# A perceiver layer in float32: queries projected first, keys turned and split with their projection, parts loaded by DMA

## The chip, the cores and the metric

The kernel runs as one program on one core of a Trainium2 chip. Its measure is the device time of one execution in microseconds (us), the median of several runs; below it stands one execution that was recorded instruction by instruction. TensorE multiplies and turns matrices, VectorE and ScalarE drain its PSUM banks, GpSimd does small sums beside them, and SyncE (SP) issues the transfers. Each engine works through its own list in order and waits on semaphores that the others raise.

## The reference

One layer over 256 latent rows of 1024 and a context of 4096 rows: cross-attention, causal self-attention, and a feed-forward product with low-rank parts, each on normed rows and each added to x. The change touches the cross-attention alone:

```python
kv = jnp.concatenate([context, latents], axis=1)
q = (latents @ Wq).reshape(bsz, q_len, HEADS, HEAD_DIM).transpose(0, 2, 1, 3)
k = (kv @ Wk).reshape(bsz, kv_len, KV_HEADS, HEAD_DIM).transpose(0, 2, 1, 3)
v = (kv @ Wv).reshape(bsz, kv_len, KV_HEADS, HEAD_DIM).transpose(0, 2, 1, 3)
q = rms_norm(q, q_norm_w)
k = rms_norm(k, k_norm_w)
qg = q.reshape(bsz, KV_HEADS, groups, q_len, HEAD_DIM)
scores = jnp.einsum('bhgqd,bhkd->bhgqk', qg, k) * scale
probs = jax.nn.softmax(scores.astype(jnp.float32), axis=-1).astype(q.dtype)
out = jnp.einsum('bhgqk,bhkd->bhgqd', probs, v)
```

The latents are the layer-normed x. There are 32 query heads of 128 in 8 groups of 4; a group shares one head of keys and values over 4352 rows (4096 of context, 256 latent).

## The kernel before

**Products in two parts.** A float32 operand is split into a high part, the value as the engine's reduced type holds it, and a low part, what is left. A product is three passes, high with high, high with low and low with high (`PASSES`). So every operand has a step on ScalarE that writes the high part and a step on VectorE or GpSimd that subtracts for the low one.

**Projection** (`project_inputs`, L198). Rows come in 34 tiles of 128: 32 of context, then 2 of normed latents. A row tile is loaded, turned by 8 transposes on TensorE (`transposes`, L381), split on ScalarE (`high`, L500) and VectorE (`low`, L608), and multiplied with Wk and then Wv (`product`, L392, 48 matmuls each). Keys are squared on ScalarE (L508), summed on VectorE (L615, L618), raised to -1/2 on GpSimd (L363) and scaled on VectorE (L625); keys and values are then stored to DRAM as float32 rows. The weights' 16 pieces of 512 KB are loaded and split during the first tile (L494, L603). The loop runs over pairs of tiles; the transposes of the next tile stand between the products.

**Queries** come last in that function: 8 blocks of 512 columns of Wq, four heads each. A block is four pieces of 512 KB, split on ScalarE (L548) and VectorE (L666), 48 products (L443), the same norm chain (L675), 8 transposes (L456), a split with the norm weights (L557, L682) and two stores of 512 KB. In between, the first group's keys are loaded and turned (`turn_keys`, L466, L564, L692).

**Cross-attention** (`cross_attention`, L724). An outer loop over the 8 groups (`body(j)`, the first and the last written out, six in a hardware loop) runs over 4 heads and, in each, over 17 steps of two key tiles. A step turns two tiles of probabilities (L953), does the next head's score products for its share of the 9 key chunks (`unit`, L941), and weighs values (`weigh_values`, L966). ScalarE takes exponentials and the high part of the probabilities (L1032, L1040), VectorE drains scores and writes the low part (L1099, L1112). Near the end of a head the row sums are spread by one product (L979). In the third head of each group but the last, the next group's keys are turned between the steps (`turn_keys`, L929), through one PSUM bank, with a split on ScalarE (L1024) and VectorE (L1085) before the next chunk may be turned; the values are split by GpSimd in the fourth (L897, L903). Keys and values of the next group are loaded whole at the start of a group, by SP, which waits in the order of its list.

`Shared` holds the buffers and semaphores that both functions use; they lie where the projection's weights were.

## Time and profile before

| | us |
|---|---|
| median of 3 runs | 2322.45 (2322.0 to 2324.46) |
| profiled execution, first to last instruction (its span) | 2319.2 |
| TensorE products busy | 2215.4 |
| TensorE weight loads busy | 1919.8 |
| VectorE busy | 1169.4 |
| ScalarE busy | 1049.5 |
| GpSimd busy | 316.3 |

No other time of the profiled execution is given than its span. Matmuls overlap each other, so TensorE's busy time says where it had work and not how fast it went. By stages: the first tile to about 43 us, the other tiles to 788.5, the queries to about 900, the first group's scores to 920.9, the steps of the cross-attention with the output projection behind them to some 2120, self-attention and the feed-forward part to the end. The profile's slices give the granted clock of TensorE as full, or nearly, in all of them.

### The profile page before, as it was taken

The page shows a single profiled execution, that of the slowest core. Times are in us where ns is not written, and L with a number is a line of the kernel's source. Part 1 is how long each engine was busy: PE and PEld are TensorE (multiplying, and loading weights), DVE is VectorE, ACT ScalarE, POOL GpSimd, SP SyncE. Part 2 cuts the span into 40 slices and gives each one's busy share as a digit, 9 for nine tenths or more (in the row PEclk, how much of TensorE's full clock was granted, in tenths as well). Part 3 has the DMA queues.
Part 4 walks back from the last instruction along what each step waited for, and adds up shares of the span by engine and source line. Part 5 has one row for each costly group of instructions (what it writes and reads, how often), then busy time and mean ns, then how long its engine had stood idle before and what let it go on. Part 6 is the DMA issues. An engine that isn't in the chain of part 4 may idle for free. (4 is left out here: it accounts for less than half of the span.)

```text
span 2319.2 us, 36903 instructions
## 1 busy us (share of the span) xinstructions
PE 2215.4 (96%) x12966; PEld 1919.8 (83%) x12966; DVE 1169.4 (50%) x2420; ACT 1049.5 (45%) x2243; POOL 316.3 (14%) x379
## 2 busy tenths in 40 slices
PE   7999999999999997999999999898999999998789
PEld 6888888888888776999989889898998999876567
DVE  4211111111111276777767767676676777644654
ACT  4111111111111254676756757576676767743543
POOL 0000000000000012022040401304013040000100
PEclk9999999999999998999999999999999999999899
DMA  6212222221211484102020020200202000385242
GB/s 218 82 56 80 63 72 63 72 76 60 81 61 49 148 288 177 49 15 96 15 93 19 11 97 19 88 20 21 87 20 93 15 15 10 107 288 178 76 67 91
DMA packets 138125, 187.74 MB, mean 81 GB/s; under 512 B 23617, under 2 KB 103745, under 8 KB 135905
## 3 DMA queue, kind: packets, MB, share of 16 engines
q1 hardware_dynamic: 137952, 185.54, 24.0%
q8 instruction: 97, 1.59, 0.3%
q14 instruction: 76, 0.61, 0.1%
HBM read 132.04 MB, written 53.48 MB: 80 GB/s over the span
## 5 line engine op out<-in xcount | busy, mean ns | idle before, releaser
L1112 DVE TENSOR_TENSOR probsT_part<-psum,probsT_part 128x512 fp32r<-128x512 f32 x544 | 375.9, 691 | 310.7 <-ACT probsT_part L1040 309.8
L966 PE MATMUL psum<-probsT_part,values_part 128*128 128x256 f32 x3264 | 499.0, 289 | 9.3 <-DVE probsT_part L1112 9.3
L941 PE MATMUL psum<-keysT_part,queries 128*128 128x512 f32 (+1 forms) x1728 | 489.8, 408 | 13.2 <-issue 9.2
L966 PEld LDWEIGHTS psum<-probsT_part,values_part 128*128 128x128 f32 x3264 | 451.1, 190 | 51.3 <-DVE probsT_part L1112 15.1
L1040 ACT ACTIVATE probsT_part<-psum 128x512 fp32r<-128x512 f32 x544 | 325.1, 598 | 347.3 <-PE psum L953 347.3
L1032 ACT ACTIVATE scores<-scores,minus_max 128x512 f32<-128x512 f32 (+1 forms) x576 | 398.8, 693 | 0.0
L392 PE MATMUL psum<-wk_part,key_rowsT_part 128*128 128x512 f32 x1632 | 380.7, 392 | 2.1 <-DVE k_out L625 1.2
L392 PE MATMUL psum<-wv_part,key_rowsT_part 128*128 128x512 f32 x1632 | 376.9, 390 | 2.7 <-DVE wv_part L603 2.7
L1099 DVE TENSOR_SCALAR_CACHE_REDUCE scores<-psum 128x512 f32<-128x512 f32 (+1 forms) x576 | 364.7, 653 | 17.8 <-PE psum L941 17.8
L392 PEld LDWEIGHTS psum<-wv_part,key_rowsT_part 128*128 128x128 f32 x1632 | 305.9, 188 | 68.0 <-DVE wv_part L603 4.6
L392 PEld LDWEIGHTS psum<-wk_part,key_rowsT_part 128*128 128x128 f32 x1632 | 305.0, 189 | 64.8 <-issue 1.4
L953 PE MATMUL psum<-ident,scores 128*128 128x128 f32 x2176 | 329.4, 274 | 18.7 <-issue 15.7
L941 PEld LDWEIGHTS psum<-keysT_part,queries 128*128 128x128 f32 x1728 | 292.7, 194 | 51.4 <-issue 15.7
L953 PEld LDWEIGHTS psum<-ident,scores 128*128 128x128 f32 x2176 | 253.5, 141 | 19.8 <-issue 16.7
L615 DVE TENSOR_REDUCE rms_small<-squares 128x8 f32<-128x1024 f32 x42 | 51.2, 1220 | 327.0 <-ACT squares L508 326.7
L508 ACT ACTIVATE squares<-psum 128x1024 f32<-128x1024 f32 x42 | 43.1, 1027 | 341.2 <-PE psum L392 324.8
L363 POOL TENSOR_TENSOR rms_small<-rms_small,minus_half 128x8 f32<-128x8 f32 x42 | 68.8, 1638 | 812.8 <-DVE rms_small L618 812.8
L514 ACT ACTIVATE v_out<-psum 128x1024 f32<-128x1024 f32 x34 | 34.9, 1026 | 318.7 <-PE psum L392 318.7
L608 DVE TENSOR_TENSOR key_rowsT_part<-psum,key_rowsT_part 128x1024 fp32r<-128x1024 f32 x34 | 41.7, 1225 | 236.6 <-ACT key_rowsT_part L500 236.5
L815 POOL TENSOR_TENSOR o_part<-o_full,ones 128x256 fp32r<-128x256 f32 x32 | 23.6, 736 | 849.5 <-DVE o_full L807 849.5
L1032 ACT ACTIVATION_READ_ACCUMULATOR scores<-scores,minus_max 128x1 f32 x576 | 111.1, 193 | 0.0
L903 POOL TENSOR_TENSOR values_part<-v_raw,values_part 128x256 fp32r<-128x256 f32 x136 | 100.2, 742 | 27.3 <-ACT values_part L1051 17.9
(159 smaller groups left out, 1693.9 us busy)
## 6 DMA issues: line engine op xcount, KB each, us to landing
k_scratch<-k_out SPq DMA_DIRECT2D x34, 512.0 KB, 2.9
v_scratch<-v_out SPq DMA_DIRECT2D x34, 512.0 KB, 3.2
k_raw<-k_scratch SPq DMA_DIRECT2D x8, 2176.0 KB, 9.3
v_raw<-v_scratch SPq DMA_DIRECT2D x8, 2176.0 KB, 13.7
key_rows<-in_ctx SPq DMA_DIRECT2D x32, 512.0 KB, 4.0
wo_raw<-in_Wo SPq DMA_DIRECT2D x16, 1024.0 KB, 7.0
w_raw<-in_Wq SPq DMA_DIRECT2D x20, 512.0 KB, 5.5
q_scratch<-q_part SPq DMA_DIRECT2D x16, 512.0 KB, 3.1
```

The lines of the kernel that those rows point to most:

```text
L363: eng.tensor_tensor(small[:, 2, :], small[:, 1, :], core.minus_half[:, :], ALU.pow).then_inc(s_rms, 1)
L392: mm = eng.matmul(ps[:, bank + half, :], rowsT[s][:, par, k, :], w_part[m][:, k, half * BANK:(half + 1) * BANK], start=(k == 0 and n == 0) ...
L508: eng.activation(square[:, :].rearrange("p (b n) -> p b n", n=BANK), ps[:, bank:bank + 2, :], ACT.Square).then_inc(s_sq, 1)
L615: eng.tensor_reduce(small[:, 0, :], square[:, :].rearrange("p (h d) -> p h d", d=DIM), AX.X, ALU.add).then_inc(s_sum, 1)
L903: eng.tensor_tensor(values[1][:, at, :], v_raw[:, at, :], values[0][:, at, :].bitcast(F32), ALU.subtract).then_inc(s_vlo, 1)
L941: mm = eng.matmul(ps[:, S_BANK + n % 3, 0:width], queries[:, m, s, (n % 2) * P:(n % 2 + 1) * P], keysT[k][:, at:at + width], start=(i == 0 ...
L953: mm = eng.transpose(ps[:, bank, k * ROWS + r * P:k * ROWS + (r + 1) * P], scores[:, m % 2, r, (2 * p + k) * P:(2 * p + k + 1) * P], core. ...
L966: mm = eng.matmul(ps[:, O_BANK + m % 2, 0:ROWS], values[s][:, 2 * p + k, :], probsT[v][:, (m + p) % 2, k, :], start=(p == 0 and k == 0 and ...
L1032: eng.activation(scores[:, m % 2, r, at:at + width], scores[:, m % 2, r, at:at + width], ACT.Exp, bias=minus_max[:, m % 2, r:r + 1], accum ...
L1040: eng.activation(probsT[0][:, (m + p) % 2, :, :], ps[:, T_BANK + (m + p) % 2, :].rearrange("p (k r) -> p k r", r=ROWS), ACT.Copy).then_inc ...
L1099: eng.tensor_scalar(scores[:, m % 2, r, at:at + width], ps[:, S_BANK + n % 3, 0:width], 1.0, None, ALU.mult, ALU.max, accum_out=unit_max[: ...
L1112: eng.tensor_tensor(probsT[1][:, (m + p) % 2, :, :], ps[:, T_BANK + (m + p) % 2, :].rearrange("p (k r) -> p k r", r=ROWS), probsT[0][:, (m ...
```

## The change

It touches three things.

**What arrives.** The context is handed over already turned and tiled (`ctxT`), and Wq in blocks whose piece lies in one run per partition (`WqB`). Both are laid out on the host before the launch; no value is changed. A context tile is then only split.

**The projection.** It begins with x: two loads, the layer norm on VectorE and GpSimd, 16 transposes, the split. Then come the 8 query blocks, with pieces 0 to 11 of Wk and Wv loaded and split beside blocks 0 to 5 (their low part on GpSimd) and pieces 12 to 15 behind the last. Then the 34 tiles, the two of latents first, written out without a loop: Wk products, Wv products, and 8 transposes of the tile's normed keys, which are split and stored as two turned parts; the values are split as they leave PSUM and stored as two parts. When all is stored, SP loads the first group's queries and its keys, chunk by chunk.

**The cross-attention.** Nothing is turned or split there but probabilities and outputs. `keysT` and the values are loaded as parts: nine key chunks per group, each when the last head of the group before has used the chunk, and five pieces of values, each when that head has weighed with them.

The diff, cut to its core:

```diff
-        self.keysT = [core.sbuf(f"keysT_part{n}", [P, KEYS], F32R, stack=stack) for n in range(2)]
-        self.k_raw = core.sbuf("k_raw", [P, KEY_TILES, DIM], stack=stack)
+        self.keysT = core.sbuf("keysT_parts", [P, 2, KEYS], F32R, stack=stack)
...
+    def load_keys(self, eng, k_scratch, j, c):
+        at, width = chunk_columns(c)
+        eng.dma_start(self.keysT[:, :, at:at + width].bitcast(F32),
+                      k_scratch[bass.ds(j, 1), :, :, at:at + width].rearrange("o p n k -> (o p) n k")
+                      ).then_inc(self.s_key[c], 16)
...
+    def later(c):
+
+        first = [HALVES * (c + 1) + 3] if c + 1 < BLOCKS else []
+        return first + [HALVES * (c + 2) + h for h in range(3)] if c + 2 < BLOCKS else first
...
+            def load_q_weights(n):
+                wait(eng, s_qwlo, n - 3)
+                c, h = n // HALVES, n % HALVES
+                eng.dma_start(q_raw(n).rearrange("p (k n) -> p k n", n=BANK),
+                              a["WqB"][:, c, 2 * h:2 * h + 2, :]).then_inc(s_wq[n % 4], 16)
...
+                w, k = a["Wk" if n < HID_TILES else "Wv"], n % HID_TILES
+                if n < EARLY:
+                    wait(eng, s_wlo, n - 1)
+                    loaded = s_w[n % 2]
+                else:
+                    eng.wait_ge(s_qwlo, PIECES - 4 + n - EARLY + 1)
+                    loaded = s_wl[n - EARLY]
+                eng.dma_start(w_raw(n), w[k * P:(k + 1) * P, :]).then_inc(loaded, 16)
...
+            def load_rows(u):
+                if u < 4:
+                    eng.wait_ge(s_wlo, EARLY - 2 + u - 1)
+                else:
+                    eng.wait_ge(s_xlo, u - 1)
+                eng.dma_start(rows[:, u % 2, :], ctx[:, key_tile(u), :]).then_inc(s_rows[u % 2], 16)
...
+            def store_k(u):
+                t = key_tile(u)
+                eng.wait_ge(s_klo, u + 1)
+                for n in range(2):
+                    eng.dma_start(k_scratch[:, :, n, t * P:(t + 1) * P].rearrange("h p k -> p h k"),
+                                  kT_out[:, u % 2, n, :].bitcast(F32).rearrange("p (h k) -> p h k", k=P)
+                                  ).then_inc(s_kst[u % 2], 16)
...
+            for t in range(ROW_TILES):
+                eng.dma_start(core.x[:, t, :], a["x"][0, t * P:(t + 1) * P, :]).then_inc(s_x[t], 16)
             eng.dma_start(core.ident[:, :], a["ident"]).then_inc(s_const, 16)
...
+            for n in range(4, EARLIEST):
+                load_q_weights(n)
+            for c in range(BLOCKS):
+                pieces = later(c)
+                for i, n in enumerate(pieces):
+                    load_q_weights(n)
+                    if i in (0, 2) and 2 * c + i // 2 < EARLY:
+                        load_weights(2 * c + i // 2)
+                if c > 0:
+                    store_q(c - 1)
+            for n in range(EARLY, 2 * HID_TILES):
+                load_weights(n)
+            load_rows(2)
+            load_rows(3)
+            store_q(BLOCKS - 1)
+            for u in range(TILES):
+                if u + 2 < TILES and u >= 2:
+                    load_rows(u + 2)
+                store_v(u)
+                store_k(u)
...
+                eng.wait_ge(s_kst[n], 16 * TILES)
+                eng.wait_ge(s_vst[n], 16 * TILES)
             for m in range(GROUP):
                 eng.dma_start(shared.queries[:, m, :, :].bitcast(F32), q_scratch[0, :, :, m, :]).then_inc(shared.s_q[m], 16)
-            for i in (Q_PAIRS - 2, Q_PAIRS - 1):
-                store_q(i, 0)
...
+            def low_weights(n):
+                eng.wait_ge(s_whi, n + 1)
+                eng.tensor_tensor(w_piece(1, n), w_raw(n), w_piece(0, n).bitcast(F32), ALU.subtract).then_inc(s_wlo, 1)
...
+            for c in range(BLOCKS):
+                scale(c)
+                for n in (2 * c, 2 * c + 1):
+                    if n < EARLY:
+                        low_weights(n)
+            for u in range(TILES):
+                scale(BLOCKS + u)
...
+            def q_product(c, h):
+                n = HALVES * c + h
+                eng.wait_ge(s_qwlo, n + 1)
...
+            def keys(u):
+                eng.wait_ge(s_xlo, u + 1)
+                wait(eng, s_krow, u - 1)
+                if u == 1:
+                    eng.wait_ge(s_qrow, BLOCKS)
+                for k in range(HID_TILES):
+                    if u == 0:
+                        eng.wait_ge(s_wlo, k + 1)
+                        if k == 5:
+                            q_transposes(BLOCKS - 1)
+                    mm = product(u, k_bank(u), wk_part, k)
+                mm.then_inc(s_k, 1)
...
+            def turn_keys(u):
+                eng.wait_ge(s_krow, u + 1)
+                wait(eng, s_klo, u)
+                for h in range(KV_HEADS):
+                    mm = eng.transpose(ps[:, KT_BANK + h // 4, (h % 4) * P:(h % 4 + 1) * P],
+                                       k_out[:, h * P:(h + 1) * P], core.ident[:, :])
+                mm.then_inc(s_kt, 1)
...
+            eng.wait_ge(s_xlo, ROW_TILES)
+            for c in range(BLOCKS):
+                wait(eng, s_qrow, c - 1)
+                for h in range(HALVES):
+                    q_product(c, h)
+                    if h == 2 and c > 0:
+                        q_transposes(c - 1)
+            for u in range(TILES):
+                keys(u)
+                values(u)
+                turn_keys(u)
...
+            for c in range(BLOCKS):
+                eng.wait_ge(s_qp, HALVES * (c + 1))
+                squares(q_bank(c), c)
+                for i, n in enumerate(later(c)):
+                    high_q_weights(n)
+                    if i in (0, 2) and 2 * c + i // 2 < EARLY:
+                        high_weights(2 * c + i // 2)
+                if c == BLOCKS - 1:
+                    for n in range(EARLY, 2 * HID_TILES):
+                        high_weights(n)
+                q_high(c)
+            for u in range(TILES):
+                if 2 <= u + 1 < TILES:
+                    high_rows(u + 1)
+                eng.wait_ge(s_k, u + 1)
+                squares(k_bank(u), BLOCKS + u)
+                high_values(u)
+                high_keys(u)
...
+            for c in range(BLOCKS):
+                q_norm(c)
+                for n in later(c):
+                    low_q_weights(n)
+                if c == BLOCKS - 1:
+                    for n in range(EARLY, 2 * HID_TILES):
+                        low_weights(n)
+                q_low(c)
+            for u in range(TILES):
+                if 2 <= u + 1 < TILES:
+                    low_rows(u + 1)
+                k_norm(u)
+                low_values(u)
+                low_keys(u)
...
+            def load_keys(j, c):
+
+                eng.wait_ge(s_qk, UNITS * (4 * j - 1) + 2 * c + 2)
+                shared.load_keys(eng, k_scratch, j, c)
+
+            def load_values(j, c):
+                at = slice(2 * PIECE * c, min(2 * PIECE * (c + 1), KEY_TILES))
+                wait(eng, s_pv, STEPS * (4 * j - 1) + min(PIECE * (c + 1), STEPS))
+                eng.dma_start(value_parts[:, :, at, :].bitcast(F32),
+                              v_scratch[bass.ds(j, 1), :, :, at, :].rearrange("o p n t d -> (o p) n t d")
+                              ).then_inc(s_val[c], 16)
...
-                    load_k(j + 1)
...
-                    load_v(j + 1)
                 for m in range(GROUP):
                     ending = m == GROUP - 1 and final(j)
+                    if m == GROUP - 1 and not final(j):
+                        for c in range(CHUNKS):
+                            load_keys(j + 1, c)
...
                 if not final(j):
+                    for c in range(V_PIECES):
+                        load_values(j + 1, c)
                     store(eng, j, GROUP - 1)
...
-            def turn_keys(j, c):
-
...
                     eng.wait_ge(s_q[m], 16 * (j + 1))
                 if m == 0 and n % 2 == 0:
-                    eng.wait_ge(s_klo, CHUNKS * j + n // 2 + 1)
...
                 eng.wait_ge(s_plo, index + 1)
-                if m == 0:
-                    eng.wait_ge(s_vlo, STEPS * j + p + 1)
+                if m == 0 and p % PIECE == 0:
+                    eng.wait_ge(s_val[p // PIECE], 16 * (j + 1))
...
+def in_tiles(ctx, Wq):
+
+    return {
+        "ctxT": ctx.reshape(CTX_TILES, P, HID_TILES, P).transpose(3, 0, 2, 1).reshape(P, CTX_TILES, HID),
+        "WqB": Wq.reshape(HID_TILES, P, HEADS * DIM // BANK, BANK).transpose(1, 2, 0, 3),
+    }
```

## Rows read from the trace of the kernel before

**Rows 1.** Windows: us, busy of PE, PEld, DVE, ACT, POOL; clock; DMA share; GB/s.
```profile
788.00:893.00 105.00, 100.32 (x478) 82.80 (x476) 67.45 (x73) 50.89 (x54) 11.46 (x7) 0.98 0.71 245
...
921.00:2030.00 1109.00, 1070.79 (x7450) 982.88 (x7450) 776.74 (x1918) 750.13 (x1792) 224.96 (x308) 0.98 0.13 47
```

**Rows 2.** Timeline of one tile on TensorE: start, us, engine, line, operation.
```profile
405.03 11.14 PE L392 MATMUL psum<-wk_part,key_rowsT_part 128*128 128x512 f32 x48
...
426.89 1.03 PE L381 MATMUL psum<-ident,key_rows 128*128 128x128 f32 x8
...
427.68 11.15 PE L392 MATMUL psum<-wk_part,key_rowsT_part 128*128 128x512 f32 x48
```

**Rows 3.** Timeline, TensorE in the cross-attention, the heads' mark L979.
```profile
985.50 0.60 PE L979 MATMUL psum<-inverse_sums_diagonal,ones 128*128 128x256 f32 x2
...
1022.01 0.60 PE L979 MATMUL psum<-inverse_sums_diagonal,ones 128*128 128x256 f32 x2
...
1054.47 0.60 PE L979 MATMUL psum<-inverse_sums_diagonal,ones 128*128 128x256 f32 x2
```

**Rows 4.** Timeline, TensorE behind the loop's jump back, idle time before in brackets.
```profile
1194.00 0.65 PE L953 MATMUL psum<-ident,scores 128*128 128x128 f32 x4 [2.96 <-issue]
```

**Rows 5.** DMA issues by line: count, KB each, median us to landing.
```profile
k_scratch<-k_out SPq DMA_DIRECT2D x34, 512.0 KB, 2.9
...
w_raw<-in_Wq SPq DMA_DIRECT2D x20, 512.0 KB, 5.5
```

**Rows 6.** Windows, columns as in group 1: ten us behind the cross-attention.
```profile
2050.00:2060.00 10.00, 8.78 (x39) 6.94 (x39) 5.31 (x5) 3.50 (x3) 0.00 (x0) 1.00 1.01 360
```

**Rows 7.** Timeline of one query block, all engines.
```profile
853.25 11.15 PE L443 MATMUL psum<-wk_part,key_rowsT_part 128*128 128x512 f32 x48
...
853.80 1.22 DVE L615 TENSOR_REDUCE rms_small<-squares 128x8 f32<-128x1024 f32 x1 [1.53 <-ACT squares L508]
...
857.06 1.23 DVE L675 TENSOR_TENSOR key_rows<-psum,rms_small 128x1024 f32<-128x1024 f32 x1 [1.84 <-POOL rms_small L363]
...
861.79 2.35 DVE L666 TENSOR_TENSOR wk_part<-k_out,wk_part 128x1024 fp32r<-128x1024 f32 x2
...
864.24 1.03 PE L456 MATMUL psum<-ident,key_rows 128*128 128x128 f32 x8
```

**Rows 8.** Timeline: the first transposes, and the layer norm's statistics of x.
```profile
4.53 1.97 PE L381 MATMUL psum<-ident,key_rows 128*128 128x128 f32 x8 [4.53 <-DMA ident<-in_ident]
...
67.90 1.28 DVE L90 BATCH_NORM_STATS2 ln_stats<-x_rows 128x6 f32<-128x512 f32 x2
...
71.32 0.56 POOL L114 TENSOR_TENSOR ln_mv<-ln_mv,minus_half 128x1 f32<-128x1 f32 x1 [1.08 <-DVE ln_mv L94]
```

**Rows 9.** Groups by line and shape: count, busy us, mean ns, idle before.
```profile
L608 DVE TENSOR_TENSOR key_rowsT_part<-psum,key_rowsT_part 128x1024 fp32r<-128x1024 f32 x34 | 41.7, 1225 | 236.6 <-ACT key_rowsT_part L500 236.5
...
L655 DVE TENSOR_SCALAR key_rows<-x_rows,ln_mv 128x1024 f32<-128x1024 f32 x2 | 1.5, 806 | 0.0
...
L1833 POOL TENSOR_TENSOR x_rows<-x_rows,f_bias 128x1024 f32<-128x1024 f32 x2 | 4.7, 2395 | 4.9 <-DMA f_bias<-in_bias 4.9
```

**Rows 10.** Timeline: from the projection into the cross-attention.
```profile
903.73 0.42 SPq L836 DMA_DIRECT2D v_raw<-v_scratch  x1
...
903.92 13.98 PE L941 MATMUL psum<-keysT_part,queries 128*128 128x512 f32 x54 [4.03 <-PEq L270]
...
920.86 1.09 PE L953 MATMUL psum<-ident,scores 128*128 128x128 f32 x8 [2.96 <-ACT scores L1032]
```

**Rows 11.** Timeline: GpSimd beside VectorE in the cross-attention.
```profile
1186.26 0.73 POOL L903 TENSOR_TENSOR values_part<-v_raw,values_part 128x256 fp32r<-128x256 f32 x1
...
1187.48 0.48 DVE L1125 TENSOR_SCALAR inverse_sums_diagonal<-ident,row_sum 128x128 f32<-128x128 f32 x2
...
1187.77 0.80 POOL L903 TENSOR_TENSOR values_part<-v_raw,values_part 128x256 fp32r<-128x256 f32 x1
```

**Rows 12.** Timeline, TensorE: a query block behind a stop.
```profile
816.35 12.71 PE L443 MATMUL psum<-wk_part,key_rowsT_part 128*128 128x512 f32 x48 [1.53 <-DVE wk_part L666]
```

More of the change, by code:

```diff
@@ L383, in transposes @@
                 mm.then_inc(s_t, 1)
-            def product(bank, par, w_part, ready):
-                for k in range(HID_TILES):
-                    if ready is not None:
-                        eng.wait_ge(s_wlo, ready + k + 1)
-                    for n, (s, m) in enumerate(PASSES):
-                        for half in range(2):
-                            mm = eng.matmul(ps[:, bank + half, :], rowsT[s][:, par, k, :],
-                                            w_part[m][:, k, half * BANK:(half + 1) * BANK],
-                                            start=(k == 0 and n == 0), stop=(k == HID_TILES - 1 and n == 2))
-                return mm
@@ L486, in _ @@
-            turn_keys(CHUNKS - 1)
-            q_transposes(i, 1)
+            def q_product(c, h):
+                n = HALVES * c + h
+                eng.wait_ge(s_qwlo, n + 1)
+                for i in range(2):
+                    k = 2 * h + i
+                    for t in range(ROW_TILES):
+                        for order, (s, m) in enumerate(PASSES):
+                            mm = eng.matmul(ps[:, q_bank(c) + t, :], rowsT[s][:, t, k, :],
+                                            q_piece(m, n)[:, i * BANK:(i + 1) * BANK],
+                                            start=(k == 0 and order == 0), stop=(k == HID_TILES - 1 and order == 2))
+                mm.then_inc(s_qp, 1)
@@ new lines, in product @@
+            def product(u, bank, w_part, k):
+                for order, (s, m) in enumerate(PASSES):
+                    for half in range(2):
+                        mm = eng.matmul(ps[:, bank + half, :], rowsT[s][:, u % 2, k, :],
+                                        w_part[m][:, k, half * BANK:(half + 1) * BANK],
+                                        start=(k == 0 and order == 0), stop=(k == HID_TILES - 1 and order == 2))
+                return mm
+            def keys(u):
[10 more added lines that the diff above has]
+                mm.then_inc(s_k, 1)
@@ new lines, in values @@
+            def values(u):
+                wait(eng, s_vlo, u)
+                if u == 0:
+                    eng.wait_ge(s_qlo, BLOCKS)
+                    eng.wait_ge(s_wlo, EARLY)
+                for k in range(HID_TILES):
+                    if u == 0 and k >= EARLY - HID_TILES:
+                        eng.wait_ge(s_wlate, HID_TILES + k - EARLY + 1)
+                    mm = product(u, V_BANK, wv_part, k)
+                mm.then_inc(s_v, 1)
+            def turn_keys(u):
[5 more added lines that the diff above has]
+                mm.then_inc(s_kt, 1)
@@ L1095, in drain_unit @@
                     wait(eng, s_pt, STEPS * (G - 1))
-                if isinstance(j, int) and (G, n) == (1, 0):
-                    for par in range(2):
-                        eng.wait_ge(shared.s_qst[par], 16 * KV_HEADS)
                 eng.tensor_scalar(scores[:, m % 2, r, at:at + width], ps[:, S_BANK + n % 3, 0:width], 1.0, None,
```

652 lines of the change are left out of this document (210 added, 442 removed).

## The prediction, made blind

> **What bounds the kernel now.** I read first the windows of the trace, stretch by stretch, then one tile, one query block and one group of heads in the order of time. In the cross-attention TensorE is busy 1070.79 of 1109 us and VectorE 776.74 [rows 1]: TensorE sets the pace, and what is taken off its queue comes off the time. The same holds for a tile of keys and values: 48 products with Wk, 48 with Wv and 8 transposes of the next context tile follow each other without a gap, 22.65 us from one Wk product to the next, of which the transposes take 0.79 (426.89 to 427.68) [rows 2]. The rows of L979 mark one point in each of the 32 query heads. From one to the next it is 32.46 us in a plain head and 36.51 in the third head of a group, in which the next group's keys are turned [rows 3]; of the 31 distances seven are 36.49 to 36.51, five are 39.47 to 41.50, where the loop over the groups jumps back, the last is 34.79, and the others 32.42 to 32.55. At the jump TensorE stands still for "issue", 2.96 us and then once more [rows 4]. That loop stays. The last chain of the page reaches only into the feed-forward part and says nothing of these stages; behind the cross-attention nothing changes.
>
> **The change: turning in the cross-attention.** Out go 272 key transposes, 34 in each group, with their two splits on ScalarE and VectorE, and GpSimd's splits of the values. Only what stood on TensorE counts: in the third head 36.51 - 32.46 = 4.05, the transposes (34 x 0.79 / 8 = 3.4) and the wait for the splits behind them. Seven groups turn keys inside this stage, so 7 x 4.05 = 28.4 us go. What is late next is the plain head's own 32.46, for which nothing else was in the way. The new waits are for loads. Chunk c of the next keys is issued when the last head's score products of that chunk are done, and is wanted one head, about 32 us, later; a piece of values is free when the last head has weighed with its four steps, and is wanted some 25 us after that. A load of 512 KB, the size of a key chunk, landed in 5.5 us [rows 5], so I cost these waits at nothing; SP, which waits in order, has the query load and the output stores behind them, and both are wanted later still. Were a chunk late, TensorE's queue would stand. At the five jumps back the last two pieces of values (1 MB and 0.25 MB) are now on the DMA engines just as TensorE refetches its code. Bounds: 0, and a doubled first stop, 5 x 2.96 = 14.8 us; I take +3, near nothing, because 1.25 MB at 360 GB/s [rows 6] are through in 3.5 us, most of it before the jump.
>
> **The change: context and keys in the projection.** 256 context transposes leave (32 x 0.79 = 25.3 us) and 34 sets of key transposes enter the same queue (26.9); the first group's turning (34 transposes) stood in the query stage and goes there too. A tile is again 96 products and one set of transposes, 22.65 us. The set waits for the tile's normed keys; the like chain of a query block ran from its last product, 0.79 before 853.25, to 858.29, 5.8 us [rows 7], and some 10.9 of Wv products lie between, so it hides. VectorE has five operations of 1.23 us and less a tile, ScalarE four of about that, in 22.65: hidden too. Stores double to four of 512 KB a tile, which with the load makes 2.6 MB in 22.65 us, 116 GB/s against 360 seen elsewhere [rows 6]. 34 x 22.65 = 770.1 us.
>
> **The change: the start.** Now x must land, be normed, turned and split before the first product, where before a context tile was turned at once, at 4.53 [rows 8]. Statistics of both tiles take 67.90 to 71.88, 4.0 us [rows 8]; a norming 0.81, transposes 1.97 a set at the start, the split 1.23 on VectorE and, as I take it, 1.1 on ScalarE, then the first weight piece, again 1.23 [rows 8, 9]. With gaps, and the second tile's norming beside the first's transposes: 4.5 + 4.0 + 0.9 + 2 x 1.97 + 1.1 + 1.3 + 1.3 = 17.0. Block 0 has 10.99 us of products [rows 7]; the first run slow, as the 1.97 against 0.79 shows, for which I add 1.7. Block 0 ends at 29.7.
>
> **The change: queries first, with the other weights beside them.** A block is 864.24 - 853.25 = 10.99 of products and 0.79 of transposes, 11.78 [rows 7]; seven more, 82.5. VectorE's chain in a block runs from 853.80 to 864.14, 10.34 us, so it has 1.4 to spare. New beside it, in blocks 0 to 5: two pieces of Wk or Wv a block, split high on ScalarE and low on GpSimd. GpSimd's 128x1024 subtraction is bounded by the like-sized addition, 2.395 us [rows 9]: 4.8 a block, hidden behind TensorE as long as the data come. SP issues in order: a piece of Wk waits for GpSimd's split of the piece two before it, and the Wq loads queue behind that. And the data must come: four pieces of Wq, two of the others and two stored halves are 8 x 0.524 = 4.19 MB a block. At the fullest ten microseconds I found in the trace, 360 GB/s [rows 6], that is 11.65 us; at the mean of the old query stage, 245 GB/s [rows 1], 17.1. I take 12.6: the need is near the best rate, while the old mean includes a start and an end with nothing to load; a Wq piece, 5.5 us to landing [rows 5], may take about 9 before VectorE runs out of work. So 6 x 0.8 = 4.8, bounds 0 and 6 x 5.3 = 32. The last transposes and the wait for the last split inside the first key tile: 1.6. End of the tiles: 29.7 + 82.5 + 4.8 + 1.6 + 770.1 = 888.7.
>
> **The change: the crossing.** The last tile must be turned, split (some 3.7 us) and stored, four times 512 KB at 2.9 to landing for one [rows 5], about 10.5; only then are queries and keys loaded, 13 issues of 0.42 [rows 10], and all engines meet when SP is through, at 16. The score products of the first head took 13.98, then 2.96 passed to the first transposes [rows 10]; without the values' split on ScalarE I take 2.2. Together 32.2, bounds 26 (loads land behind issue) and 40 (5.4 MB hold up the products). The steps start at 888.7 + 32.2 = 920.9, where they started at 920.86: the whole front comes out even.
>
> **The sum.** 0 - 28.4 + 3 = -25.4 on the span of 2319.2: 2293.8. The median of the runs shown is 3.25 above the span; with that kept, 2297.
>
> **The rivals.** *Two engines at one door.* VectorE's low splits of Wq and GpSimd's low splits of Wk read SBUF at the same time in blocks 0 to 5. The trace has a sign of it: GpSimd's L903, 0.73 alone, took 0.80 beside VectorE's two SBUF-only operations of L1125, while VectorE lost nothing [rows 11]. If each kind holds the other off for its length, VectorE waits 1.05 for the first subtraction of a block (it begins 1.35 us before VectorE is ready) and 2.4 for the second: 10.34 + 3.45 = 13.8 a block, 2.0 over, 12 in six blocks in place of 4.8: 2304; if both are waited out whole, 2312. Against it: 0.07 is little. The Trainium skill, page "SBUF — State Buffer", section "Who interferes with whom", says that a VectorE instruction with two SBUF inputs and a GpSimd instruction that reads SBUF hold a shared port against each other for a whole instruction; by that rule the time is this rival's, by the row alone it is the forecast's.
>
> *Code behind data.* The first stop at each jump doubles: +14.8 in place of +3, 2309. For it: the value loads fall on the jump. Against: they are over in about 4 us.
>
> *Starved queries (the other side).* Buffers come back only after VectorE and GpSimd, SP issues in order, and the loads keep to the old stage's mean, 245 GB/s: 17.1 us a block. TensorE, standing still in each, also runs slow after it, as a block in the old stage did, 12.71 for 11.15 after a stop of 1.53 [rows 12]: 5.3 + 1.6 = 6.9 over, six times, 41 in place of 4.8: 2333. From 17.0 us a block on, all included, the change is slower than before. Against: in the old stage blocks ran at 11.78 with 3.15 MB each, 267 GB/s, without a stop.
>
> *It does not do what it says.* The third head stays at 36.5 because something besides the turning holds it: 2325. Against: the plain heads.
>
> *Better.* No stop in the query stage and a crossing of 26: 2286.
>
> **How the numbers follow.** A difference under about 0.2%, 4.6 us, cannot be told from none here. Forecast 0.48 (its own range 2289 to 2306), one door 0.25, code 0.08, starved 0.08, not doing 0.03, better 0.08. All but the starved case and the one that does not do it are faster; two of these together could come to within 0.2%, for which I move 0.04: faster 0.85, same 0.07, slower 0.08. The range from 2284 to 2315 leaves out the starved case, the one that does not do it, and some tails.
>
> **What would show it.** Distances of 32.5 us between all heads but the jumps; tiles of 22.65; the first query product near 17; query blocks of 11.8 to 13, the idle time before them ended by VectorE (Wq low) with a late DMA behind it, or, in the rival, GpSimd's subtractions well over 2.4 us or VectorE's over 1.22 beside them; the first steps of the cross-attention near 921. The forecast is wrong if blocks take over 15 us, if score products wait for keys, or if the jumps cost over 11 us each.

## The result and the profile after

The changed kernel takes 2298.43 us (median of four runs, 2296.02 to 2300.74) beside 2323.45 for the kernel before (2322.0 to 2325.24): a ratio of 0.988, interval 0.987 to 0.990. The forecast was 2297, the range 2284 to 2315. The execution profiled after has a span of 2299.0 and took 2300.74, the longest of its four. Against the profiled span of before that is 20.2 less, against medians 25.0; the ledger below goes by spans.

Stage by stage, each row the time at which a stage ends:

| | forecast | after | difference of the stage |
|---|---|---|---|
| first query product | 17.0 | 15.75 | -1.3 |
| first key product | 117.0 | 119.68 | +3.9 |
| end of the first tile | 141.3 | 149.06 | +5.1 |
| end of the last tile's turning | 888.7 | 896.84 | +0.4 |
| first step of the cross-attention | 920.9 | 934.88 | +5.8 |
| last head's mark L913 (L979 before) | 25.4 less than before from the first step on | 35.1 less | -9.7 |

So the median came close to the forecast through two errors of opposite sign. The front of the kernel, forecast even, came out 14.0 us later than before (934.88 against 920.86 in [rows 10]); the cross-attention gained 9.7 more than forecast. Behind it nothing moved (289.2 us before, 290.0 after).

The windows of after; columns as in [rows 1], whose last line answers to the last one here:

```profile
64.00:104.00 40.00, 36.89 (x168) 29.36 (x168) 34.65 (x28) 24.54 (x24) 20.35 (x9) 1.00 0.92 310
...
120.00:150.00 30.00, 27.26 (x116) 22.12 (x115) 11.83 (x13) 8.60 (x9) 3.27 (x2) 0.89 0.47 175
150.00:897.00 747.00, 747.00 (x3429) 621.14 (x3428) 199.73 (x197) 127.49 (x131) 53.99 (x33) 1.00 0.40 114
897.00:935.00 38.00, 13.59 (x56) 11.02 (x56) 14.19 (x39) 2.88 (x7) 0.00 (x0) 0.73 0.88 302
...
935.00:2009.00 1074.00, 1041.49 (x7212) 959.13 (x7213) 738.62 (x1855) 716.93 (x1729) 45.76 (x62) 0.98 0.25 80
```

The tiles are as forecast: TensorE is busy in all of 747.00 us and the stores are hidden at 114 GB/s. The other three windows of the front hold the idle time. The timeline of TensorE after, through the query stage into the second tile (L426 turns a query block, L437 and L445 are products of queries and of keys or values):

```profile
49.19 1.03 PE L426 MATMUL psum<-ident,k_out 128*128 128x128 f32 x8
...
62.38 1.03 PE L426 MATMUL psum<-ident,k_out 128*128 128x128 f32 x8
...
75.82 1.03 PE L426 MATMUL psum<-ident,k_out 128*128 128x128 f32 x8
...
116.06 1.04 PE L426 MATMUL psum<-ident,k_out 128*128 128x128 f32 x8
...
119.68 6.97 PE L445 MATMUL psum<-wk_part,key_rowsT_part 128*128 128x512 f32 x30
...
134.36 14.07 PE L445 MATMUL psum<-wv_part,key_rowsT_part 128*128 128x512 f32 x48 [2.74 <-DVE kT_out_parts L612]
...
149.06 11.15 PE L445 MATMUL psum<-wk_part,key_rowsT_part 128*128 128x512 f32 x48
```

The distances between the turnings of the query blocks, from 49.19 to 116.06, are 13.19 and 13.44 (the first three lines), then 12.94, 13.43 and 13.87, 13.4 in the mean; only the one ahead of them is 11.78. The first value product starts after a stop of 2.74 and takes 14.07 in place of 11.15. SP and then TensorE at the crossing, which answers to [rows 10]:

```profile
898.55 1.00 SPq L340 DMA_DIRECT2D v_scratch<-v_out_parts  x2
899.69 2.81 SPq L348 DMA_DIRECT2D k_scratch<-kT_out_parts  x2
907.51 2.63 SPq L385 DMA_DIRECT2D queries<-q_scratch  x4
910.18 7.96 SPq L134 DMA_DIRECT2D keysT_parts<-k_scratch  x9
```

```profile
896.05 1.03 PE L478 MATMUL psum<-ident,k_out 128*128 128x128 f32 x8
918.99 13.38 PE L877 MATMUL psum<-keysT_parts,queries 128*128 128x512 f32 x54 [21.91 <-PEq L303]
934.88 1.12 PE L889 MATMUL psum<-ident,scores 128*128 128x128 f32 x8 [2.51 <-ACT scores L959]
```

Four landed stores (907.51 is when SP's wait for them ends) and 13 issues of 0.8 us lie between the last turning and the first score product. The first key chunk landed at 917.19 by the trace, 1.8 us ahead of that product, so the loads' own way was nearly as long as the row of issues. In the cross-attention the heads' marks answer to [rows 3], the jump to [rows 4]:

```profile
999.43 0.60 PE L913 MATMUL psum<-inverse_sums_diagonal,ones 128*128 128x256 f32 x2
...
1031.89 0.60 PE L913 MATMUL psum<-inverse_sums_diagonal,ones 128*128 128x256 f32 x2
...
1064.34 0.60 PE L913 MATMUL psum<-inverse_sums_diagonal,ones 128*128 128x256 f32 x2
...
1201.14 1.11 PE L889 MATMUL psum<-ident,scores 128*128 128x128 f32 x4 [4.50 <-issue]
1201.90 2.91 PE L877 MATMUL psum<-keysT_parts,queries 128*128 128x512 f32 x6
```

The two distances shown are 32.46 (the former third head) and 32.45. At each of the five jumps there is now one stop (4.50, 3.17, 5.03, 4.55, 4.87) where before there were two, of about 3.1 and 1.8. In before, the second of them at the first jump follows the line of [rows 4]:

```profile
1196.93 2.50 PE L941 MATMUL psum<-keysT_part,queries 128*128 128x512 f32 x5 [2.05 <-issue]
```

After, the six score products behind the stop take 2.91, later 1.64, and the granted clock from 1201.14 on is 0.68 over 6.8 us, so it lay at the lower of its two levels (1.2 GHz) for more than half of them.

### The profile page after: what moved, and what is told of

Same layout as the page of the kernel before. It is cut to its first block and busy times, and to the rows that moved or that the text cites. A ratio compares the mean times of both kernels' runs of the same rounds, so it can differ in the third digit from the quotient of the medians.

```text
span 2299.0 us, 35269 instructions
## 1 busy us (share of the span) xinstructions
PE 2183.8 (95%) x12710; PEld 1893.9 (82%) x12710; DVE 1207.0 (53%) x2404; ACT 1039.0 (45%) x2188; POOL 162.8 (7%) x136
## 5 line engine op out<-in xcount | busy, mean ns | idle before, releaser
L877 PE MATMUL psum<-keysT_parts,queries 128*128 128x512 f32 (+1 forms) x1728 | 487.0, 407 | 21.9 <-PEq L303 21.9
L902 PE MATMUL psum<-probsT_part,values_parts 128*128 128x256 f32 x3264 | 494.3, 287 | 10.6 <-DVE probsT_part L1025 10.6
L902 PEld LDWEIGHTS psum<-probsT_part,values_parts 128*128 128x128 f32 x3264 | 455.1, 190 | 57.1 <-DVE probsT_part L1025 19.7
L959 ACT ACTIVATE scores<-scores,minus_max 128x512 f32<-128x512 f32 (+1 forms) x576 | 398.5, 692 | 35.1 <-DVE minus_max L1019 35.1
L445 PE MATMUL psum<-wv_part,key_rowsT_part 128*128 128x512 f32 x1632 | 378.6, 391 | 2.7 <-DVE kT_out_parts L612 2.7
L445 PE MATMUL psum<-wk_part,key_rowsT_part 128*128 128x512 f32 x1632 | 379.1, 391 | 0.0
L445 PEld LDWEIGHTS psum<-wv_part,key_rowsT_part 128*128 128x128 f32 x1632 | 308.3, 189 | 67.6 <-DVE kT_out_parts L612 3.2
L445 PEld LDWEIGHTS psum<-wk_part,key_rowsT_part 128*128 128x128 f32 x1632 | 303.8, 188 | 61.6
L877 PEld LDWEIGHTS psum<-keysT_parts,queries 128*128 128x128 f32 x1728 | 291.9, 193 | 57.9 <-issue 22.1
L539 ACT ACTIVATE v_out_parts<-psum 128x1024 fp32r<-128x1024 f32 x34 | 34.9, 1026 | 340.1 <-PE psum L445 340.1
L633 DVE TENSOR_TENSOR v_out_parts<-psum,v_out_parts 128x1024 fp32r<-128x1024 f32 x34 | 41.7, 1225 | 224.9 <-ACT v_out_parts L539 224.9
L437 PE MATMUL psum<-wv_part,key_rowsT_part 128*128 128x512 f32 x384 | 92.7, 400 | 8.9 <-DVE wv_part L584 8.9
```

The source lines that it names most:

```text
L437: mm = eng.matmul(ps[:, q_bank(c) + t, :], rowsT[s][:, t, k, :], q_piece(m, n)[:, i * BANK:(i + 1) * BANK], start=(k == 0 and order == 0), ...
L445: mm = eng.matmul(ps[:, bank + half, :], rowsT[s][:, u % 2, k, :], w_part[m][:, k, half * BANK:(half + 1) * BANK], start=(k == 0 and order ...
L877: mm = eng.matmul(ps[:, S_BANK + n % 3, 0:width], queries[:, m, s, (n % 2) * P:(n % 2 + 1) * P], keysT[k][:, at:at + width], start=(i == 0 ...
L902: mm = eng.matmul(ps[:, O_BANK + m % 2, 0:ROWS], values[s][:, 2 * p + k, :], probsT[v][:, (m + p) % 2, k, :], start=(p == 0 and k == 0 and ...
L959: eng.activation(scores[:, m % 2, r, at:at + width], scores[:, m % 2, r, at:at + width], ACT.Exp, bias=minus_max[:, m % 2, r:r + 1], accum ...
```

## The experiments

Two questions were open: what holds the query stage and the first tile, and why the jumps became cheaper instead of dearer. Times stand beside 2298.43 for the changed kernel; the kernel before measured 2321.5 to 2323.5 beside all of them.

**Query stage: the second low split later.** GpSimd in blocks 0 to 5:

```diff
                     if n < EARLY:
+                        if n % 2 == 1:
+                            eng.wait_ge(s_qwlo, EARLIEST + 4 * (c + 1))
                         low_weights(n)
```

> The changed kernel with one wait more: in blocks 0 to 5 GpSimd's second low split of a block (Wk or Wv) starts only when VectorE has done its four low splits of Wq in that block. One door (VectorE and GpSimd hold each other off for whole instructions): the VectorE low splits of Wq that lasted 3.42 us go back to 1.21, those of 2.27 stay, since the first split is not moved; a query block falls from 13.43 us to 11.8 to 12.4, and the kernel becomes 5 to 8 us faster. Supply (the loads set the block): VectorE's durations do not matter; the block stays at 13.4 or grows, since the second weight buffer comes free later, and the kernel is 0 to 5 us slower.

Measured: 2292.82 (2287.27 to 2294.41), 5.6 less. The view of one line shows VectorE's low splits of Wq (L584 after, L586 here; least, median and most in ns, 48 to 112 us), after first and the experiment second:

```profile
L584 DVE TENSOR_TENSOR wv_part<-v_out_parts,wv_part x20: 1208/1730/3433, 48.3 to 108.7; 128x1024 fp32r<-128x1024 f32 x20
```

```profile
L586 DVE TENSOR_TENSOR wv_part<-v_out_parts,wv_part x21: 1209/1214/2383, 46.3 to 110.0; 128x1024 fp32r<-128x1024 f32 x21
```

The splits of 3.4 us are gone, those near 2.3 stay. GpSimd's second splits, which took 2.5 to 3.3 us in blocks 1 to 5 of the changed kernel, are back at the 2.4 of the first ones. Of the five blocks three now take 11.8 us, and the first key product starts at 114.11, 5.6 earlier. The other two still take 12.8 and 13.2, with ScalarE waiting for DMA.

**Query stage: weights not loaded again.**

```diff
                 w, k = a["Wk" if n < HID_TILES else "Wv"], n % HID_TILES
+                if 2 <= n < EARLY:
+                    return
                 if n < EARLY:
-                    wait(eng, s_wlo, n - 1)
                     loaded = s_w[n % 2]
...
```

> The changed kernel, but pieces 2 to 11 of Wk and Wv are not loaded: their splits run on what lies in the two load buffers, so keys and values are computed with other weights. 1 MB of the 4.19 MB of a query block is gone, and all splits stay. One door: VectorE's low splits of Wq still last 2.27 and 3.42 us beside GpSimd's, blocks 1 to 5 stay at 13.0 us or above, and the first key product starts at 117 to 120. Supply: the blocks fall to about 11.8 us, and the first key product starts at about 111.

Measured: 2295.36 (one run). The same view, and the window of 64 to 104 us:

```profile
L585 DVE TENSOR_TENSOR wv_part<-v_out_parts,wv_part x20: 1209/1741/3420, 47.3 to 107.7; 128x1024 fp32r<-128x1024 f32 x20
```

```profile
64.00:104.00 40.00, 36.73 (x169) 29.15 (x168) 34.65 (x28) 24.16 (x24) 21.74 (x10) 1.00 0.71 237
```

With some of the loads gone (237 GB/s in place of 310, the DMA engines busy 0.71 in place of 0.92) the blocks are where they were: 74.81 to 88.20 is 13.39. The loads did not set the block of 13.4. The first key product starts at 118.65.

**Both together**, the two edits above in one kernel.

> The changed kernel with GpSimd's second low split of a block later and with pieces 2 to 11 of Wk and Wv not loaded (other weights, as in the run without them). With the split later alone, two of the six blocks were still 12.8 and 13.2 us, with ScalarE waiting for DMA. If the loads are the next limit behind the door: all blocks 11.8, first key product at 111 to 113 in place of 114.1. If it is still the door (VectorE's low splits of 2.27): the two blocks stay at 12.8 and 13.2, and the key product starts at 114.

Measured: 2289.95 (one run). All blocks take 11.78, the first key product starts at 111.48, and TensorE is busy without a gap:

```profile
L587 DVE TENSOR_TENSOR wv_part<-v_out_parts,wv_part x21: 1209/1211/2277, 46.4 to 105.3; 128x1024 fp32r<-128x1024 f32 x21
```

```profile
64.00:104.00 40.00, 40.00 (x190) 33.37 (x189) 31.14 (x31) 25.81 (x26) 23.12 (x11) 1.00 0.72 257
```

So two limits lay one behind the other: the door (VectorE's and GpSimd's splits, each longer beside the other), 13.4 us a block, and behind it the loads, about 13 in two blocks. Taking away the second alone brings the first key product 1.0 forward. Whether the second limit is the rate of the loads or their late issue was not separated: the later split also gives its buffer back later, and SP waits for that.

**First tile: the late weights first.** SP's list:

```diff
+                if c == BLOCKS - 1:
+                    for n in range(EARLY, 2 * HID_TILES):
+                        load_weights(n)
                 if c > 0:
                     store_q(c - 1)
-            for n in range(EARLY, 2 * HID_TILES):
-                load_weights(n)
```

> The changed kernel with SP's list altered in one place: the loads of the last four weight pieces (12 to 15) stand ahead of the store of query block 6 in place of behind it. If that store's wait is what makes these pieces late: TensorE's stop of 2.74 us ahead of the last part of the first value product shrinks to below 0.5, that product runs in 11.2 in place of 14.07, and the kernel is 3 to 6 us faster (5.5 most likely: 2.7 of stop and 2.9 of slow clock). If the four pieces are late because the DMA engines are full or because the buffers come free late: the stop stays above 2, and the time stays within 1 us.

Measured: 2293.43 (2290.45 to 2296.31), 5.0 less. SP issues in the experiment:

```profile
111.80 4.91 SPq L322 DMA_DIRECT2D v_out_parts<-in_Wv  x4
119.40 0.82 SPq L334 DMA_DIRECT2D q_scratch<-kT_out_parts  x2
```

In the changed kernel the four loads are issued from 120.57 on, behind the store of block 6. TensorE in the experiment:

```profile
126.96 4.34 PE L446 MATMUL psum<-wk_part,key_rowsT_part 128*128 128x512 f32 x18
131.14 11.05 PE L446 MATMUL psum<-wv_part,key_rowsT_part 128*128 128x512 f32 x48
```

No stop and no slow product: the first tile takes 142.81 - 119.36 = 23.45 in place of 29.4.

**Crossing: the first group's loads early.** The new function waits for the last key product and for the stores of all tiles but the last, and issues the queries and eight of the nine chunks:

```diff
+                if u == TILES - 1:
+                    load_first_group()
                 store_v(u)
                 store_k(u)
...
-            for m in range(GROUP):
-                eng.dma_start(shared.queries[:, m, :, :].bitcast(F32), q_scratch[0, :, :, m, :]).then_inc(shared.s_q[m], 16)
-            for c in range(CHUNKS):
-                shared.load_keys(eng, k_scratch, 0, c)
...
+            shared.load_keys(eng, k_scratch, 0, CHUNKS - 2)
```

> The changed kernel with the first group's queries and eight of its nine key chunks loaded ahead of the last tile's stores; only the chunk that holds the last tile's rows is loaded behind them. If the crossing (38.0 us from the last turning's end to the first transposes) is long because 13 loads are issued one after another behind the stores: TensorE's stop of 21.9 falls to 9 to 12, the crossing to 25 to 28, and the kernel is 10 to 13 us faster. If it is the stores' landing and the first head's score products, which wait for chunk 7 in any case: the crossing stays above 34, and the kernel is less than 4 us faster.

Measured: 2289.16 (2287.2 to 2289.34), 9.3 less. TensorE:

```profile
892.26 1.04 PE L486 MATMUL psum<-ident,k_out 128*128 128x128 f32 x8
906.99 13.64 PE L885 MATMUL psum<-keysT_parts,queries 128*128 128x512 f32 x54 [13.69 <-PEq L303]
923.14 1.09 PE L897 MATMUL psum<-ident,scores 128*128 128x128 f32 x8 [2.50 <-ACT scores L967]
```

The crossing is 30.1 in place of 38.0, and the stop 13.7 in place of 21.9: between the two expectations. The loads explain 8 of the 38; the rest is the last tile's own way (split, four stores, 12.5 us to SP's next issue at 905.59) and the first head's products with the exponential behind them (16.2).

**Jumps: the last values behind the jump.**

```diff
-                    for c in range(V_PIECES):
+                    for c in range(V_PIECES - 2):
                         load_values(j + 1, c)
                     store(eng, j, GROUP - 1)
+                    for c in range(V_PIECES - 2, V_PIECES):
+                        load_values(j + 1, c)
```

> The changed kernel with the loads of the last two value pieces of a group (1.25 MB) moved behind the store of the group's last output, so that they are issued after the jump back and not on it. If the code that TensorE fetches at the jump waits behind these data: the stop of 4.4 us (mean of five) shrinks to about 3, as in the kernel before, and the kernel is 5 to 9 us faster, unless a second stop comes back. If the data have nothing to do with it: stops and time stay within 1 us. If the pieces are now too late for their products: a new stop by DMA stands before the products with values, and the kernel is slower.

Measured: 2286.59 (2281.91 to 2289.2), 11.8 less. The stops are 2.79, 3.32, 2.75, 2.90 and 2.67 (mean 2.9 against 4.4). Behind the third and fourth TensorE went on at full speed, behind the others slowly; the first and the third:

```profile
1196.89 1.11 PE L891 MATMUL psum<-ident,scores 128*128 128x128 f32 x4 [2.79 <-issue]
1197.65 2.91 PE L879 MATMUL psum<-keysT_parts,queries 128*128 128x512 f32 x6
...
1467.25 0.65 PE L891 MATMUL psum<-ident,scores 128*128 128x128 f32 x4 [2.75 <-issue]
1467.66 1.63 PE L879 MATMUL psum<-keysT_parts,queries 128*128 128x512 f32 x6
```

The traces' DMA records point to the cause. Code arrives in packets of 16 KB on a queue of its own, q8. In before, after, this experiment and the next, all 25 stops of over 1.2 us for "issue" at the jumps (10 in before, 5 in each other) end 1.3 to 1.7 us after such a packet has landed; that the queue carries TensorE's code is inferred from this. In the changed kernel the packet starts 4.5 to 4.9 us after the last head's mark at four jumps, at the other, with the stop of 3.17, 2.7; in the experiment 2.6 to 2.9 at all five. So the moved loads had held the packet up. Not explained is why they spare the second jump, where they are issued at the same place (1.3 us behind the mark): its stop is 3.0 to 3.5 us in the five experiments above that keep these loads, too. DMA packets by queue around the first jump, 1198.6 to 1199.8 after and 1194.2 to 1195.5 in the experiment:

```profile
DMA packets 114, 0.48 MB, mean 397 GB/s; under 512 B 1, under 2 KB 2, under 8 KB 112
...
q1 hardware_dynamic: 112, 0.45, 94.5%
q8 instruction: 1, 0.02, 5.3%
```

```profile
DMA packets 2, 0.02 MB, mean 19 GB/s; under 512 B 0, under 2 KB 0, under 8 KB 0
...
q8 instruction: 1, 0.02, 5.9%
```

**Jumps: the kernel before without its turning.**

```diff
-                        if m == 2 and not final(j) and p in TURN_AT:
-                            turn_keys(j + 1, TURN_AT[p])
...
-                    eng.wait_ge(s_klo, CHUNKS * j + n // 2 + 1)
+                    eng.wait_ge(s_klo, n // 2 + 1)
...
```

> The kernel before, without the key transposes of the cross-attention and their two splits on ScalarE and VectorE: all groups work with group 0's turned keys, so the scores of groups 1 to 7 are computed with other keys; loads of keys and values, and GpSimd's split of the values, stay. If the turning alone costs 4.05 us in each of seven third heads: these fall from 36.51 to 32.45 and the span from 2319 to 2291 (24 to 33 less). The jumps: if what changed them in the changed kernel (one stop of 3.2 to 5.0 in place of two of about 3 and 2) is the values loaded across them, they stay here as before, excess 7.9 in the mean and two stops; if it is the shorter code of a group, the second stop goes here too.

Measured: 2272.73 (one run), span 2270.9: 48.3 less than before, not 24 to 33. The third heads are 32.43 to 32.47, the 28.4 as worked out. The five jumps give another 24.3; some 4.4 are lost elsewhere (2.2 of them ahead of the first head's mark, plain heads of up to 32.63). At the first jump:

```profile
1188.05 0.65 PE L953 MATMUL psum<-ident,scores 128*128 128x128 f32 x4 [2.49 <-issue]
1188.45 1.64 PE L941 MATMUL psum<-keysT_part,queries 128*128 128x512 f32 x6
```

One stop of 2.4 to 2.75, no second one, and no slow stretch: a jump costs 3.0 over a plain head of 32.5 where it cost 7.9. The loads stay where they were. What differs is the code: in before, three 16 KB packets fall into the first 7 us behind the last mark of a loop pass, and the second stop of [rows 4] ends 1.4 behind the third; here two packets do, and only the first is waited for. That the code of a pass is shorter, so that a packet's border falls elsewhere, is argued from this and not tried by itself.

**No jump at all**, after and before:

```diff
-        with eng.Fori(1, KV_HEADS - 1) as j:
+        for j in range(1, KV_HEADS - 1):
             body(j)
```

> The changed kernel with the six middle groups of the cross-attention written out, in place of a hardware loop; the order of all work and the value loads stay. If the jump is what stops TensorE (its code must be fetched anew): all heads are 32.45 apart, the five excesses (6.75 in the mean) go, and the kernel is 30 to 34 us faster. If half of it is the value loads at that place, whatever the code does: a stop of 1.5 stays there, and the gain is 20 to 26. If code read in a row cannot keep up with TensorE either: new stops inside the heads, and little gain or a loss.

Measured: 2263.86 (2261.04 to 2264.72), 34.6 less. All heads but the last are 32.42 to 32.48 apart; where the jump was, TensorE goes straight on:

```profile
1191.47 0.98 PE L902 MATMUL psum<-probsT_part,values_parts 128*128 128x256 f32 x6
1192.29 0.60 PE L889 MATMUL psum<-ident,scores 128*128 128x128 f32 x4
1192.65 1.64 PE L877 MATMUL psum<-keysT_parts,queries 128*128 128x512 f32 x6
```

> The kernel before, with its six middle groups written out in place of the loop. Its five jumps cost 7.9 us over a plain head in the mean, 39.4 in all. If that is the jump's: the third heads of 36.5 stay, all others are 32.4 to 32.55, and the kernel comes to about 2283. The change without jumps on either side is then 2263.9 against 2283, 19 to 20 us, which should be the sum of its other terms: 28.4 of turning, less 14 lost in front of the steps, less some 4 by which runs differ. If the second stop of each jump belongs to the key and value loads at a group's start and not to the jump: a stop of about 2 stays at each group's start, and the kernel comes to about 2293.

Measured: 2281.79 (2280.31 to 2282.3), 40.5 less than the 2322.28 of the kernel before beside it. The third heads are 36.45 to 36.49, all others but the last 32.42 to 32.50: the second stop was the jump's too. TensorE where the first jump was:

```profile
1191.40 0.98 PE L966 MATMUL psum<-probsT_part,values_part 128*128 128x256 f32 x6
1192.22 0.60 PE L953 MATMUL psum<-ident,scores 128*128 128x128 f32 x4
1192.58 1.64 PE L941 MATMUL psum<-keysT_part,queries 128*128 128x512 f32 x6
```

Without jumps on either side the change gives 2281.8 - 2263.9 = 17.9. By the spans it is 19.1 (2280.3 and 2261.2): 28.4 of turning, less 8.0 by which the steps start later here (930.58 against 922.57), within 1.3.

**Together.** The edits of the late split, the late weights, the values and the first group's loads in one kernel, and then without the loop as well:

> The changed kernel with four edits together: the second low split of a block later, the last weight pieces ahead of the store, the last value pieces behind the jump, the first group's loads early. If their gains lie in stages of their own and add up: 5.5 + 6 + 11 + 11 = 33 us less than the changed kernel, about 2265. If one gives back what another gains (the query stage and the late weights share SP's list and the same buffers): 2270 to 2280.

Measured: 2269.38 (2265.36 to 2270.28), ratio to before 0.977 (0.975 to 0.978). Alone they gave 5.6 + 5.0 + 11.8 + 9.3 = 31.7, together 29.1: they add up but for 2.6, which is near what the runs differ by.

> The changed kernel with the four edits together and the six middle groups written out. In the run of the four edits the five jumps still cost 4.9, 6.1, 4.4, 3.0 and 5.7 us over a plain head, 24 in all. If what is left there is the jump alone: all heads 32.45 apart, 24 us less than the four edits, about 2245. If the value loads, which the order puts behind the store, now come late for their products because no jump gives them time: new stops by DMA ahead of the products with values, 2250 to 2265.

Measured: 2246.70 (2245.52 to 2250.48), ratio to before 0.968 (0.967 to 0.969). All heads but the last are 32.43 to 32.47 apart, and no new stop came in the steps. This is the fastest version found.

## Why the prediction came out, step by step

- **The turning, -28.4: right.** Seven third heads went from 36.5 to 32.45, in after and in the kernel before without its turning alike. Nothing was late behind it, and no score product waited for a key chunk.
- **The jumps, +3: wrong in sign.** Their excess over a plain head fell from 7.9 to 6.75 in the mean, -5.9 in five. The step that failed is "that loop stays": its code did not stay. Without the turning the second stop goes and the first shortens (excess 3.0, the experiment on before; that its shorter code is the reason is argued, as said there). The values on the jump then cost what I had called the rival *Code behind data*: the first stop grew from 3.1 to 4.4. I had weighed that rival as a loss on top of an unchanged jump; its mechanism is there, 1.5 us a stop and some slow clock behind it (11.8 us in five), but it ate into a gain that I had not seen. The Trainium skill, page "Runtime: NRT & Kernel Launch", section "Instruction fetch mechanics", says that code comes in blocks of 16 KiB and that a taken branch out of the present window makes the engine wait for a fetch; the packets and the 25 stops agree. That this fetch is held up by data stands on the runs here, for four jumps of five.
- **The query stage, 12.6 a block: mis-sized, because the wrong rival was taken.** Blocks took 13.4; *Two engines at one door* had 13.8, from waits of 1.05 and 2.4 on VectorE's splits, and the trace shows splits of 2.27 and 3.42 where 1.21 is the bare one, 1.06 and 2.2 over. I had held 0.07 us on a 0.73 us operation [rows 11] against it. That row had little to say on it: there the two VectorE operations are of 0.24 each with one tile operand, not 1.2 with two. The Trainium skill, page "SBUF — State Buffer", section "Who interferes with whom", whose rule was weighed in the prediction, agrees with these 2.27 and 3.42. My own cause, the loads, is the next limit: 319 GB/s from 64 to 104 us and two blocks of about 13 once the splits are apart. The five slow blocks cost 66.87 - 5 x 11.78 = 8.0 in place of the 4.8 for six. With a start 1.3 earlier (15.75 in place of 17.0) and a first block 0.7 slower, the first key product came 2.7 late.
- **The first tile, 1.6 over a plain one: mis-sized, 6.7.** The prediction followed SP's order for the early pieces of Wk, behind GpSimd's splits, and not for the last four: they stand behind the store of query block 6, whose wait ends at 119.7 and whose issues end at 120.5, and the first value product needs them. Putting them ahead gives 5.0 back.
- **The tiles, 22.65: right**, 33 distances of 22.65 to 22.67.
- **The crossing, 32.2 with bounds 26 and 40: mis-sized, 38.0.** To SP's first issue behind the stores it took 10.7 where 10.5 were allowed. The 13 issues were costed at 0.42, from a single one in [rows 10]; in a row they took 2.63 + 7.96, 0.8 each (alone, later in the same trace, 0.55 each), and the first score product came 11.5 behind the first of them in place of 5.5. That is 6.0, and the products with the wait behind them were 0.3 shorter.
- **The range held, by luck in part.** A loss of 14.0 in front of the steps, where none was forecast, and a gain in them 9.7 beyond the forecast left 4.3; with the 0.8 behind the steps that is the 5.2 by which the profiled span misses its 2293.8. The median misses by 1.4, since the profiled execution is the slowest of four. Query blocks and crossing lay inside their own bounds; the jumps did not, because their bound ended at nothing, although two stops of 3 and 2 us stood in the trace and the code around them was about to change.

What stays open: what part the shorter code and what part the place of a packet's border has in the cheaper jump; why the second jump is spared by the loads; and why the executions of one kernel differ by up to 7 us. The clock behind a stop (below) may be a part of that; with one trace of each kernel it is not shown.

## What to carry to other kernels

When an operation leaves a hardware loop, price the jump anew: the code's length decides how many fetches TensorE waits for, and data issued on the jump can delay them; where a loop jumps back only a few times, written-out code was worth 35 to 40 us here. Put elementwise work of VectorE and GpSimd on SBUF buffers side by side only after looking for one operation of that size beside the other. A load that is moved on an in-order issue list is as late as the wait ahead of it, and a row of issues costs more than one issue times their number.

## What was not expected of the hardware

- Each stop at a jump ended 1.3 to 1.7 us behind the landing of a 16 KB code packet, and at four jumps of five such a packet came some 2 us later where 1.25 MB of data were issued shortly before. Written-out code, which is longer, was never waited for in the cross-attention.
- After a stop of about the same length TensorE's granted clock is not the same. Ahead of the first value product: after a stop of 2.74 us (after) it was 0.55 over the next 6.8 us and the product took 14.07, after 2.09 us (second split later) 0.75 and 12.85, but after 2.34 us (no jump) and 2.89 us (weights not loaded) 1.00, and 11.20 and 11.18. So that product differs by up to 2.9 us between these traces, and a jump by as much within one (38.2 and 35.4 us a head behind stops of 2.79 and 2.75, with the values behind the jump).
- Nine key chunks in a row, eight of 512 KB and one of 256 KB, took 0.88 us an issue and four queries 0.66; alone, later in the trace, each kind takes about 0.55.
